# Weight units one to a batch, an earlier first chunk, and half of x^T's split on GpSimd

### Which function is being tuned?

```python
q, k, v = split(x @ W_qkv + b_qkv)
A = softmax(where(tril, q @ k.T / sqrt(512), -inf))
C = w0 * v_prev + w1 * v + w2 * v_next        # v shifted by one row
out = A @ C - diag(A)[:, None] * (w2 * v_next)
x = layernorm(x + out)                         # eps 1e-5
def ternary(w):                                # w: 2048 x 512, 512 x 2048
    scale = max(mean(abs(w)), 1e-8)
    return clip(round(w / scale), -1, 1)
h = gelu(x @ ternary(W1).T + b1)               # exact gelu, 2048 wide
x = layernorm(x + h @ ternary(W2).T + b2)
```

### What was edited?

- Batch 0 takes the mean of |W|. Batches 1 to 4 each make one unit of W1, batches 5 and 6 one unit of W2. The other two units of W2 are loaded raw at the end of attention, and VectorE makes them ternary in chunk 0 (`w2_tile`).
- Of the four remainders of x^T per batch, GpSimd takes the last two; VectorE's first two stand elsewhere.
- Chunk 0: its transposes have four banks, and the first two go ahead of value tile 5; its remainders and sums come earlier; a one-element gelu stands ahead of the first use of that function. The normalisations of attention's last two row tiles go into group 0.
- Chunk 1: its rows come with those of chunk 0, in `x1`, and VectorE's transposes of them stand in group 1 instead of group 0.
- `rest` (the share of the diagonal) of tile 1 stands in iteration 3, behind `v` tile 6 and next to its residual.

```diff
@@ -51,7 +51,8 @@
 SUM_AT = {("y", 0, 1): (0,), ("y", 0, 2): (1,), ("y", 0, 3): (2,), ("exp", 0): (3,), ("exp", 1): (4, 5),
           ("exp", 2): (6, 7), ("exp", 3): (8, 9), ("y", 1, 0): (10,), ("y", 1, 1): (11,), ("y", 1, 3): (12,),
           ("exp", 4): (13, 14), ("exp", 5): (15,)}
-SUM_BATCH = 2
+
+EARLY = 2
 Q = 32
 
...
 
 
-            with eng.Fori(0, SUM_BATCH) as b:
-                batch(b, False)
-            batch(SUM_BATCH, False, kind="sums")
+            batch(0, False, kind="sums")
             with eng.Fori(0, NG) as g:
-                batch(g + (SUM_BATCH + 1), False, kind="unit", g=g)
+                batch(g + 1, False, kind="w1", g=g)
+            with eng.Fori(0, EARLY) as g:
+                batch(g + (NG + 1), False, kind="w2", g=g)
             batch(B - 1, True)
...
                     sp.dma_start(v_next[P - 1:P, i % 4, :], zero_row[0:1, :]).then_inc(next_landed[i % 4], 16)
 
-            def batch(b, last, kind="plain", g=0):
+            def batch(b, last, kind="last", g=0):
 
                 if last:
 
-                    sp.wait_ge(xT_ready, B * NXC)
+                    for c in (1, 3):
+                        wait_xT(sp, B - 1, c)
                     x1_chunk = x1_dram.rearrange("(c t p) d -> c p t d", p=P, t=CT)
-                    sp.dma_start(x1[:, 0], x1_chunk[0]).then_inc(x1_loaded[0], 16)
+                    for u in range(2):
+                        sp.dma_start(x1[:, u], x1_chunk[u]).then_inc(x1_loaded[u], 16)
                 for it in range(NT):
...
                         sp.dma_start(w1_sums[:, g].rearrange("p s k n -> p (s k n)").bitcast(F32), w1_dram[g, :, GW:]).then_inc(
                             s_loaded[g], 16)
-                        if g == 0:
-                            load_w2(1)
                     store(b, NT - 3)
                     wait_full(sp, b, ("av", NT - 1), last)
-                    load_w2(2)
-                    load_w2(3)
+                    load_w2(1)
+                    for g in range(EARLY, NG):
+                        sp.dma_start(w2_raw[:, g].rearrange("p f n -> p (f n)"), w2g[g]).then_inc(w2_loaded[g], 16)
                     store(b, NT - 2)
                     store(b, NT - 1)
...
                     if it >= 1:
                         transposes(b, it - 1)
+                    if last and it == NT - 1:
+                        first_chunk(range(2))
                     if it >= 2:
                         values(b, it - 2, last)
                 values(b, NT - 2, last)
@@ -611,18 +628,17 @@
                     pe.matmul(score_ps[0][:, 0:2 * SUMS], ones[:], abs_sum[:], start=True, stop=True).then_inc(
                         sum_full, 1)
                 if last:
-                    first_chunk()
+                    first_chunk(range(2, KD))
                 else:
                     for i in range(LEAD):
                         v_tile(b + 1, i, ("next", i), b, last)
                 values(b, NT - 1, last)
 
...
-                act.wait_ge(xT_ready, (b + 1) * NXC)
-                if kind == "plain" and not last:
-                    load_xT(b + 1)
+            def batch(b, last, kind="last", g=0):
+                for c in (1, 3):
+                    wait_xT(act, b, c)
                 if kind == "sums":
                     stream(0)
                     stream(1)
-                if kind == "unit":
-                    load_unit(g, 0)
+                if kind in ("w1", "w2"):
+                    load_unit(g, kind == "w2")
                 for it in range(NT):
                     if it == 0:
                         for e in range(KD):
                             y_high(b, 0, e, last, kind)
-                    if kind == "unit" and it == 3:
+                    if kind == "w2" and it == 1:
+                        act.wait_ge(w_ternary, 4 * NG + g * 4 + 4)
+                        act.dma_start(w2_dram[g], unit_t[:, 0:GW].bitcast(F32)).then_inc(unit_stored, 16)
+                    if kind == "w2" and it == 3:
+                        act.wait_ge(unit_stored, 16 * NG + g * 16 + 16)
+                        load_xT(b + 1)
+                    if kind == "w1" and it == 3:
                         act.wait_ge(s_ready, g * 4 + 4)
                         act.dma_start(w1_dram[g], unit_t[:, 0:GW + SW].bitcast(F32)).then_inc(unit_stored, 16)
-                    if kind == "unit" and it == 5:
-                        act.wait_ge(w_ternary, g * 8 + 8)
-                        act.dma_start(w2_dram[g], unit_t[:, 0:GW].bitcast(F32)).then_inc(unit_stored, 16)
-                    if kind == "unit" and it == 6:
-                        act.wait_ge(unit_stored, g * 32 + 32)
+                    if kind == "w1" and it == 5:
+                        act.wait_ge(unit_stored, g * 16 + 16)
                         load_xT(b + 1)
                     if last and it == 5:
 
                         wait_full(act, b, ("v", NT - 1), last)
-                        act.wait_ge(unit_stored, NG * 32)
-                        for n in range(NG):
-                            act.dma_start(w1t[:, n].rearrange("p b k n -> p (b k n)").bitcast(F32), w1_dram[n, :, 0:GW]).then_inc(
-                                w1_loaded[n], 16)
+                        act.wait_ge(unit_stored, 16 * (NG + EARLY))
+                    if last and it >= 5:
+                        load_w1(it - 5)
                     if it >= 1:
                         c_high(b, it - 1)
...
-                            if kind == "unit" and e == 1:
-                                act.wait_ge(unit_stored, g * 32 + 16)
-                                load_unit(g, 1)
                     elif it >= 3:
                         normalize(b, it - 3)
+                if last:
+                    t_copy(0)
+                    t_copy(1)
+                if not last:
+                    split_x(b + 1, 0)
                 c_high(b, NT - 1)
                 if last:
+                    x_high(act, 0, 0, first=True)
                     probs_hi(b, NT - 1)
-
-                    for d in range(KD):
-                        act.wait_ge(t_full[d % 2], d // 2 + 1)
-                        act.copy(x1T_raw[:, :, d, :], first_ps[d].rearrange("p (t q) -> p t q", q=P)).then_inc(
-                            t_copied, 1)
-                    for n in range(4):
-                        if n == 2:
-                            normalize(b, NT - 3)
-                        x_high(act, 0, n, first=True)
+                    t_copy(2)
+                    t_copy(3)
+                    load_w1(3)
+                    x_high(act, 0, 1, first=True)
+                    normalize(b, NT - 3)
+
+                    act.activation(gelu_cell[:], pool_const[:, 0:1], ACT.Gelu)
+                    x_high(act, 0, 2, first=True)
+                    x_high(act, 0, 3, first=True)
                 else:
-                    for c in range(2):
-                        split_x(b + 1, c)
+                    split_x(b + 1, 1)
                     probs_hi(b, NT - 1)
                     for c in range(2, NXC):
                         split_x(b + 1, c)
                     normalize(b, NT - 3)
+
+            def t_copy(d):
+                act.wait_ge(t_full[d % 2], d // 2 + 1)
+                act.copy(x1T_raw[:, :, d, :], first_ps[d].rearrange("p (t q) -> p t q", q=P)).then_inc(t_copied, 1)
 
             def probs_hi(b, i):
...
                     tap_step, 1)
 
+            def split_x(b, c):
+                pool.wait_ge(xhi_done, b * NXC + c + 1)
+                t = slice(c * XC, (c + 1) * XC)
+                pool.tensor_tensor(xT_lo[:, :, t], xT_raw[:, :, t], xT_hi[:, :, t], ALU.subtract).then_inc(
+                    xT_ready[1], 1)
...
                         taps_of(b, it + 1)
-                    if kind == "unit" and it == 1:
+                    if kind == "w1" and it == 1:
                         for n in range(4):
                             s_sum(pool, g, n)
                 inv_std(b, NT - 3)
-                inv_std(b, NT - 2)
                 if not last:
+                    inv_std(b, NT - 2)
+                    for c in range(2, NXC):
+                        split_x(b + 1, c)
                     inv_std(b, NT - 1)
                     taps_of(b + 1, 0)
                 else:
-                    for n in range(4):
-                        t_sum(pool, 0, n, first=True)
+                    t_sum(pool, 0, 0, first=True)
+                    inv_std(b, NT - 2)
+                    t_sum(pool, 0, 1, first=True)
+                    t_sum(pool, 0, 2, first=True)
+                    t_sum(pool, 0, 3, first=True)
                     inv_std(b, NT - 1)
 
...
                                   ALU.subtract, ALU.mult).then_inc(x1_last_ready, 1)
 
-            def batch(b, last, kind="plain", g=0):
+            def batch(b, last, kind="last", g=0):
                 for e in range(KD):
                     y_low(b, 0, e, last)
-                    if kind == "unit" and e >= 1:
```

(161 more changed lines are left out.)

7 lines of the change are left out of this document (removed).

### What did one profiled run look like?

The page is one execution under the profiler, slowest core; times in us unless marked ns, Lnnn a source line. Parts: engine busy times, 40 slices in busy tenths (PEclk is TensorE's granted clock), DMA queues, the critical chain, the costliest instruction groups (busy, mean ns, idle before and its releaser), DMA issues.

```text
span 1782.6 us, 28658 instructions
## 1 busy us (share of the span) xinstructions
PE 1724.2 (97%) x9554; PEld 1498.1 (84%) x9554; DVE 1244.8 (70%) x2172; ACT 814.2 (46%) x1547; POOL 696.7 (39%) x663
## 2 busy tenths in 40 slices
PE   9999999999999999999699999999999999999997
PEld 6888888787788878788599999999999999999996
DVE  3786868788897878867556676666766667665654
ACT  2232435223232322323465566665666566665563
POOL 1546546364754646465323231332313323132220
PEclk9999999999999999999899999999999999999999
DMA  8123274335444443434712323133231323223111
GB/s 256 60 97 123 69 244 166 116 124 171 153 147 129 163 155 124 147 119 171 251 32 85 83 59 90 57 88 72 70 72 70 93 70 72 69 72 95 31 42 48
DMA packets 208075, 194.15 MB, mean 109 GB/s; under 512 B 138896, under 2 KB 141200, under 8 KB 203920
## 3 DMA queue, kind: packets, MB, share of 16 engines
q1 hardware_dynamic: 200288, 146.21, 28.2%
q10 hardware_dynamic: 7728, 47.19, 7.3%
HBM read 98.97 MB, written 45.09 MB: 81 GB/s over the span
## 4 chain that ended last, share of the span: by engine, by line
PE 72%; DVE 13%; issue 7%; POOL 5%; DMA 1%; ACT 1%; SPq 0%; DVEq 0%; POOLq 0%; ACTq 0%
PE psum L1176 26%; PE psum L1159 24%; PE psum L528 21%; DVE c_sum L909 2%; DVE rows L930 1%; DVE bn L934 1%; DVE neg_max L902 1%; POOL unit_t L326 1%; POOL v_prev L806 1%; POOL c_sum L804 1%; DVE c_lo L914 1%; POOL v_next L809 1%; PE psum L634 1%; DVE pT_lo L892 1%; DVE stage L335 1%
## 5 line engine op out<-in xcount | busy, mean ns | idle before, releaser
L1176 PE MATMUL psum<-w2t,hid_lo 128*128 128x512 f32 x1024 | 402.0, 393 | 0.0
L1176 PE MATMUL psum<-w2t,hid_hi 128*128 128x512 f32 x1024 | 401.1, 392 | 0.0
L1355 DVE TENSOR_TENSOR hid_lo<-hid,hid_hi 128x512 fp32r<-128x512 f32 x256 | 209.9, 820 | 181.6 <-ACT hid_hi L1278 181.5
L1159 PE MATMUL psum<-x_hi,weights 128*128 128x256 f32 x1024 | 254.6, 284 | 6.5 <-ACT snap L1258 5.8
L1159 PE MATMUL psum<-x_lo,weights 128*128 128x256 f32 x1024 | 255.5, 284 | 0.0
L1273 ACT ACTIVATE hid<-pre,b_col 128x256 f32<-128x256 f32 x384 | 174.8, 502 | 174.0 <-DVE pre L1350 172.7
L1176 PEld LDWEIGHTS psum<-w2t,hid_lo 128*128 128x128 f32 x1024 | 193.4, 189 | 33.8
L1176 PEld LDWEIGHTS psum<-w2t,hid_hi 128*128 128x128 f32 x1024 | 193.4, 189 | 32.3
L1159 PEld LDWEIGHTS psum<-x_hi,weights 128*128 128x128 f32 x1024 | 196.4, 192 | 14.3 <-issue 6.0
L1350 DVE TENSOR_TENSOR pre<-psum,snap 128x512 f32<-128x512 f32 x192 | 131.7, 686 | 108.8 <-ACT snap L1258 93.3
L1159 PEld LDWEIGHTS psum<-x_lo,weights 128*128 128x128 f32 x1024 | 197.2, 193 | 7.4
(11 more groups left out here) (99 smaller groups left out, 3628.0 us busy)
## 6 DMA issues: line engine op xcount, KB each, us to landing
rows<-x_in SPq DMA_DIRECT2D x64, 256.0 KB, 3.0
x_scratch<-rows SPq DMA_DIRECT2D x64, 256.0 KB, 2.4
stage<-x_scratch SPq DMA_DIRECT2D x16, 1024.0 KB, 5.6
x_rows<-x_scratch SPq DMA_DIRECT2D x15, 1024.0 KB, 5.7
x1T_raw<-x_blocks SPq DMA_DIRECT2D x240, 64.0 KB, 2.3
out<-stage SPq DMA_DIRECT2D x15, 1024.0 KB, 4.3
stage<-xT_in ACTq DMA_DIRECT2D x7, 2048.0 KB, 8.8
v_prev<-v SPq DMA_DIRECT2D x64, 224.0 KB, 2.6
```

Of the source, the lines that this page charges most:

```text
L1159: mm = pe.matmul(bank[:, j * HT:(j + 1) * HT], weight(j, k), x_part[:, n, k, :], start=(start and j == 0 and k == 0 and x_part is x_hi), s ...
L1176: mm = pe.matmul(out_ps[t], part[:, q, j, t % 2 * P:(t % 2 + 1) * P], w2t[:, g, 2 * i + j, :], start=(opens and j == 0 and part is hid_hi) ...
L1355: dve.tensor_tensor(hid_lo[:, q], hid[:, q % 2], hid_hi[:, q], ALU.subtract).then_inc(hid_ready, 1)
```

### How long did it take before?

| | |
|---|---|
| median of 3 runs | 1786.07 us (1783.66 to 1788.52) |
| profiled execution, its own time | 1784.42 us |
| its span in the profile | 1782.6 us |
| TensorE busy | 1724.2 us, 97% |
| VectorE busy | 1244.8 us, 70% |
| ScalarE busy | 814.2 us, 46% |
| GpSimd busy | 696.7 us, 39% |
| granted clock of TensorE, mean | 0.989 |

### Did it help?

Run time went down by 1.1%.

The changed kernel takes 1765.67 us (median of 4 runs, 1763.68 to 1767.39) against 1784.87 us for the kernel before beside it: ratio 0.989, 95% interval 0.9868 to 0.9912, 19 us less. The span of the profiled execution fell from 1782.6 to 1761.9 us.

What follows compares the result with a forecast made beforehand. TensorE, busy for 97% of the span, was taken as the bound, so only idle or low-clock time was recoverable; 13 us for the move into the MLP and 9 us in attention made 22 us: 1764 us, between 1753 and 1777.

Steps and rivals of the forecast that it cites:

- the move into the MLP: Stretch from attention into the MLP, where TensorE idles 17.4 us: waits removed and clock raised, 13 us gained.
- the term for attention: Attention: TensorE's 14.0 us of waits for `v` tiles shrink as VectorE's queue is relieved, 9 us gained.
- deduction of 3 us: Move into the MLP: 3 us given back for normalisations before the second sum and last stores landing before the transposes.
- 3 us for the granted clock: Move into the MLP: mean granted clock of 0.92 should rise with the waits gone, estimated at 3 us.
- The w2 tiles in chunk 0: Two units moved into chunk 0 cost VectorE about 10 us of work in its idle time; nothing counted.
- the spread of the units: Attention: every unit gets its own batch, two go to chunk 0; VectorE's load falls from 91.89 us toward 84.
- The strongest way to the other side: GpSimd's halves arrive late; transposes and w2 tiles delay the first chunk's sums on late transfers: 1792 us; slower 0.03.

### Why was the prediction right, and where its steps missed?

**The total.** 1764 us was forecast from 1786 us, 1765.67 us was measured against 1784.87 us, within the range of 1753 to 1777 us: 19 us less, where 22 us were forecast. The cause is of the kind that was forecast: TensorE's work is unchanged (1724.2 and 1723.5 us busy), and VectorE, whose queue it waited for, was relieved at three places. That the sum came so near is in part luck: the terms of the move into the MLP came to 3 us too much, the term for attention to 2 us too little, and some of them were right in size only. The main cause in the MLP is the place of chunk 1's transposes: with these alone back in group 0 the kernel took 1774.17 us (10.0 us longer), because they waited 5.39 us for the stores of attention's last rows while the sum behind them kept TensorE waiting 8.1 us. What the earlier start of chunk 0 and the gelu ahead of its first use gave by themselves was not tried; with the transposes alone put back, the MLP took the 928.4 us of the kernel before. In attention there are two causes, and either undone alone loses about what attention had gained (10.8 us): with two of four remainders of x^T back on VectorE 1773.62 us (9.5 us longer), with a second weight unit's work back in each of four batches 1778.37 us (12.0 us longer). Each of these differences is uncertain by about 5 us, so that 9.5 and 12.0 us do not differ clearly.

**The move into the MLP, 13 us forecast, 9.9 us measured.** The step took back 13.4 us, as TensorE's waits of 7.6 us for the sum `pre` and 5.8 us for the copy `snap` would go. That held in the main: 7.6 us became 0.2 us, of 5.8 us there 1.8 us were left, and 1.8 us of waits for remainders went too, 13.2 us in all. Its deduction of 3 us was for the normalisations ahead of the second sum and the stores ahead of the transposes; neither cost anything visible, as the transposes ran at 859.71 us without a wait. So this deduction was wrong in kind, and a new wait of 3.9 us stood in its place: that the two sizes are near is luck. The step also added 3 us for the granted clock. The clock did rise, from 0.85 to 0.94 over the 58 us behind the first MLP matmul, but TensorE's busy time in the MLP fell by only 0.7 us (903.7 to 903.0 us): much of the low clock of before lay in time in which TensorE waited anyway (0.50 from 870 to 878 us, 0.45 us of them busy), and the changed kernel has a low clock of its own behind the new wait. Measured, the sum is 13.2 less 3.9 plus 0.7 us.

**The w2 tiles in chunk 0, nothing forecast, 4 to 6 us measured for tiles and additions side by side.** This step failed. It put the tiles, about 10 us of work at 0.49 and 0.75 us an operation, where VectorE has idle time, and counted nothing. GpSimd adds b2 to the rows of chunks 0 and 1 from 881.6 to 894.2 us, and beside that the same operations, and the remainders TensorE waits for, took 1.5 to 1.8 us. The first sum of group 3 came late, at 890.03 us behind them, TensorE waited 3.9 us, and the granted clock of the ten microseconds from 893 us on was 0.76. With the additions cut to one column the operations took 0.48 to 0.75 us and the kernel 1758.92 us, 6.4 us less (uncertain by about 5 us; in the profiled executions the MLP is 3.9 us shorter). A kernel without the w2 tiles was not tried, so what the additions alone would have cost is open; that the additions beside the tiles cost about this much is shown. The change itself also made the additions one train. GpSimd's timeline of the kernel before has them apart, the first four while TensorE waited anyway; the changed kernel has chunk 0's four behind the sums `x_sum` of chunk 1, which waited 29.25 us for their transfers, and so right ahead of chunk 1's four:

```profile
861.22 6.03 POOL L1306 TENSOR_TENSOR stage<-stage,b_row 128x512 f32<-128x512 f32 x4
896.45 5.93 POOL L1306 TENSOR_TENSOR stage<-stage,b_row 128x512 f32<-128x512 f32 x4
```

```profile
881.56 12.60 POOL L1338 TENSOR_TENSOR stage<-stage,b_row 128x512 f32<-128x512 f32 x8
```

No run puts these additions back in their old place. The Trainium skill, in "SBUF — State Buffer", section "Who interferes with whom", says that a VectorE instruction with two SBUF inputs contends with a GpSimd instruction that reads SBUF, and one with at most one SBUF input, outside the 2-port modes, does not. The trace agrees for two operations: `hid_lo`, with both inputs in SBUF, took 1.75 us, and the sum `pre` behind it, with one input in PSUM, took 0.68 us beside the same additions. `w_below`, which reads one SBUF tile, took 1.51 instead of 0.48 us, so one input alone did not protect an operation here; whether it ran in a 2-port mode no view shows.

**Attention, 9 us forecast, 10.8 us measured.** The direction and size held, the reading of the waits did not. The 9 us were an estimate that was not added up from waits, so its nearness shows little. The 14.0 us of waits for `v` tiles were ascribed to the remainders between them. They were eight waits of 1.3 to 1.5 us, one in each batch, 11 us in all, and five short ones. With only the diagonal's share of tile 1 back in its old place, eight such waits came back, 9.6 us in all, seven of them of 1.3 to 1.4 us: most of the 14.0 us was `v` tile 6 behind that operation. With only the remainders back, 6.3 us came back, at the boundaries between batches. That the spread of the units frees VectorE was forecast only as part of the sum; it had a price of its own, 2.0 us of wait for `c_lo` of tile 6 in each of four batches.

**The diagonal's share of tile 1** was given no term, and rightly for the total: put back alone, the kernel takes 1764.26 us, no difference. It trades a wait for `v` tile 6 in all eight batches for one for residual 1: the trade loses 0.9 us in each of the four batches with a W1 unit and wins 0.8 to 1.2 us in three of the others. The new one is 2.4 us once in each of the four batches with a W1 unit, where ScalarE's copy of the probabilities, and so VectorE's remainder, already comes late. ScalarE's timeline of the changed kernel shows what it waited for:

```profile
377.37 0.62 ACT L790 CAST c_hi<-c_sum 128x512 fp32r<-128x512 f32 x1 [8.25 <-POOL unit_t L337]
377.90 0.47 ACT L785 CAST pT_hi<-psum 128x384 fp32r<-128x384 f32 x1
```

Its store of the unit waits for GpSimd's four sums of the unit, and the copies stand behind it. The two batches with a W2 unit, without these sums, have waits of 0.6 and 0.2 us there.

**The strongest way to the other side** was that GpSimd's remainders of x^T come after TensorE needs them, and that the transposes and the w2 tiles hold up the first chunk's sums on late transfers. It did not occur in that form: GpSimd's remainders take 2.40 us where VectorE's take 1.22 us, but TensorE's weight loads waited only 0.5 us in all for any remainder, and the transposes found the stores landed. The w2 tiles did hold up a sum, beside GpSimd's additions and not on a transfer, for 3.9 us.

### What carries over to other kernels?

Idle time of VectorE is not room for work until GpSimd's timeline beside it is read: beside a train of GpSimd's additions, VectorE operations with two SBUF tiles as inputs took 1.7 to 1.8 us here instead of 0.7 us, and one with a single SBUF tile 1.5 instead of 0.5 us; only the sum with an input in PSUM kept its 0.68 us. An operation that waits for a transfer belongs behind the sums that TensorE needs next, even when it is short itself: 2.5 us of transposes moved by one group were worth 10 us. And a wait named after one operation (`v`) can have several causes in the queue ahead of it; count its places per batch before ascribing its whole sum to one of them.

### What did the runs show that was not expected?

Waits add up over the two causes in attention, time does not. The waits of TensorE there (without the 4.1 us for the first load) are 29.1 us in the kernel before, 18.1 us in the changed one, 24.1 us with the remainders back and 22.9 us with the second unit back: 6.0 and 4.8 us for the two, 10.8 of the 11.0 us. Yet undoing one costs 9.5 us and the other 12.0 us. The stretch from the start to the first MLP matmul, in the kernel before, the changed one, with the remainders back, with the second unit back, and with b2 added to one column, shows where a part of the excess is (length, then TensorE's busy us):

```profile
0.00:854.20 854.20, 820.49 (x3922) 681.58 (x3923) 649.50 (x1228) 267.42 (x476) 447.19 (x407) 0.99 0.44 145
0.00:843.40 843.40, 820.57 (x3923) 680.85 (x3924) 617.15 (x1198) 269.14 (x480) 489.19 (x425) 0.99 0.44 144
0.00:854.10 854.10, 825.12 (x3923) 683.38 (x3924) 631.83 (x1214) 269.22 (x480) 451.77 (x409) 0.99 0.44 143
0.00:856.20 856.20, 828.40 (x3922) 688.11 (x3923) 642.61 (x1230) 269.99 (x480) 490.33 (x425) 0.98 0.43 141
0.00:846.40 846.40, 823.38 (x3922) 682.92 (x3923) 615.52 (x1198) 269.14 (x480) 489.45 (x425) 0.99 0.43 144
```

TensorE's idle time nearly adds up as well: 6.2 and 5.0 us more, where the kernel before has 10.9 us more than the changed one. What comes on top is busy time of the same matmuls, which take longer at a low granted clock: 4.5 us with the remainders back and 7.8 us with the second unit back. The last line is a warning: the attention of that kernel is the changed one's, and still TensorE was busy 2.8 us longer in that execution. So from single profiled executions the 4.5 us are hardly clear. With the second unit back the mean granted clock of the whole kernel was 0.985 to 0.989 in all five runs, against 0.990 to 0.992 in the changed kernel; with the remainders back it was 0.991 to 0.993, no lower. Lost clock is shown for the second unit; for the remainders what came on top of the waits is open. So is why the clock falls behind one wait and not behind another: in the changed kernel it was 0.77 and 0.80 in the eight microseconds around and behind a wait of 2.44 us that ended at 173.9 us, and 1.00 around and behind one of 2.46 us that ended at 278.2 us.
